# Two-layer graph convolution with layer norm: tiles of 125 nodes, one-hots for eight panes at a time, edges gathered from the inputs, early x products

### What is the reference?

```python
def sage_conv(x, edge_index, Wl, bl, Wr):
    src, dst = (edge_index[0], edge_index[1])
    agg = jax.ops.segment_sum(x[src], dst, num_segments=N_NODES)
    cnt = jax.ops.segment_sum(ones, dst, num_segments=N_NODES)
    agg = agg / jnp.maximum(cnt, 1.0)[:, None]
    return agg @ Wl.T + bl + x @ Wr.T

h = jax.nn.relu(sage_conv(x, edge_index, W1l, b1l, W1r))       # 256 -> 512
out = sage_conv(h, edge_index, W2l, b2l, W2r)                  # 512 -> 256
result = layernorm(x + out)                                    # no affine
```

### What does the change do?

- A tile is 125 nodes (25 tiles exactly), a full strip 500 columns, the last strip 125.
- A pane is 5 targets with one chunk of 128 edges, a window four panes. A chunk's edges are fetched straight from `dst` and `src`, by two indirect DMAs per group of up to 100 panes; a first indirect fetch of 32 edges per pane and group finds where each pane's edges begin. The DRAM table of edge rows is gone.
- VectorE makes the one-hots of sources and keys for eight panes in two instructions; before, one for four chunks of sources, one small one for targets, and one per chunk for keys.
- For strips 0 to 3 the product x W1r is made ahead of the first layer ("early x"), stored by ScalarE, and added to the aggregate's product by VectorE; ScalarE applies bias and relu to that.
- Strip 0 has no quarters any more: its A is run whole, after its windows. The low parts of x are made by VectorE, not GpSimd.
- Degrees come from a one-hot of targets and small matmuls, and are inverted per node and then spread; z and residual lie in two DRAM tensors; loads and stores of 125 rows go as 120 + 5.
- The last stage uses all eight banks in turn, without a hardware loop.

```diff
-    PANE, PPW = 8, 2
-    CH = 2
-    CPW = CH * PPW
-    SB = 512
+    T = N // ST
+    SB = TPS * T
+    PANE = 5
+    WPN = 4
+    BATCH = 2
+    SLOTS = BATCH * WPN
+    CAP = P
+    HOIST = 4
...
+            def fetch(to, ap, index, landed):
+                G.indirect_dma_start(to, None, ap.rearrange("(e o) -> e o", o=1),
+                                     bass.IndirectOffsetOnAxis(index, 0)).then_inc(landed, 16)
+            def gather(g):
...
+                fetch(chunk_dst[0:GS, :], dst, chunk_index[0:GS, g:g + 1], gathered)
+                fetch(chunk_src[0:GS, :], src, chunk_index[0:GS, g:g + 1], gathered)
...
-            def window_hots(b, k, first=False):
...
-                V.tensor_tensor(hot_src[:, k % 2], iota_src, src_.broadcast_to([P, P, CPW]), ALU.is_equal)
...
-                for j in range(CPW):
-                    V.tensor_scalar(hot_key[:, (k % 2) * CPW + j, 0:KEYS], iota_key,
-                                    slot_key[:, k * CPW + j:k * CPW + j + 1], None, ALU.is_equal)\
-                        .then_inc(hot_ready, 1)
+            def hot_batch(b, i):
...
+                V.tensor_tensor(shaped(hot_src[:, at % 2, :, 0:n]), pattern(iota_src, P), shaped(src_), ALU.is_equal)
...
+                V.tensor_tensor(shaped(hot_key[:, at % 2, :, 0:n]), pattern(iota_key, KEYS), shaped(key_),
+                                ALU.is_equal).then_inc(hot_ready, 1)
...
+            def join_hidden(s, m):
+
+                dve.wait_ge(h_summed, s * HT + m + 1)
...
+                V.tensor_tensor(hT[:, m, :], bank[HID[m % 2]][:, 0:SB], early_x[s][:, m, :], ALU.add)\
+                    .then_inc(h_joined, 1)
...
+            def sum_early(s, m):
...
+                for k in range(FT):
+                    ins = mm(bank[HID[m % 2]][:, 0:SB], w1T[:, FT + k, m * P:(m + 1) * P], early_xT[:, s % 2, k, :],
+                             k == 0, k == FT - 1)
+                ins.then_inc(early_summed, 1)
...
             def sum_window(b, k):
...
+                for u in range(panes_in(b, k)):
+                    j = k % BATCH * WPN + u
+                    ins = mm(bank[BUILT[at % 2]][:, u * KEYS:(u + 1) * KEYS], hot_src[:, batch % 2, :, j],
+                             hot_key[:, batch % 2, :, j])
+                ins.then_inc(window_summed, 1)
```

More of the change, by code:

```diff
@@ L150, in bass_sage_resnorm @@
         y = take(TPS * D).rearrange("p (n f) -> p n f", f=D)
+        take = carve(xs.rearrange("p n f -> p (n f)"))
+        all_keys, all_srcs = take(EC), take(EC)
+        take = carve(xs.rearrange("p n f -> p (n f)"))
+        column_sums = take(SB)
         def split_weights(words):
@@ L155, in split_weights, with areas @@
                     words[:, 2 * FT * H:].rearrange("p (m o) -> p m o", o=2 * D))
[L157 to L164, removed]
+        def areas(first, last):
+            return counts[:, first * STRIP:last * STRIP].bitcast(fp32)
+        take = carve(areas(2, 4))
@@ L171, in bass_sage_resnorm @@
-        k_win, k_dst, k_tile, k_src, k_sum = (take(EC, i32) for _ in range(5))
+        early_xT = take(2 * FT * SB).rearrange("p (b k c) -> p b k c", b=2, c=SB)
+        early_x.append(w1_in.rearrange("p k m f -> p (k m f)")[:, 0:HT * SB].rearrange("p (m c) -> p m c", c=SB))
+        take = carve(areas(5, 6))
+        weights_first = take(WW)
+        early_x.append(take(HT * SB).rearrange("p (m c) -> p m c", c=SB))
+        weights_later = areas(1, 2)[:, 0:WW]
+        take = carve(areas(1, 2))
@@ L172, in bass_sage_resnorm @@
+        starts_below = take(TR * NG * GS // 2, fp16).rearrange("p (t w) -> p t w", t=TR)
+        pane_start = take(NG * GS // 2, fp16)
+        near = take(NG * ROW, i32).rearrange("p (g e) -> p g e", e=ROW)
+        near_below = take(NG * ROW).rearrange("p (g e) -> p g e", e=ROW)
+        dst_i, dst_next = take(EC, i32), take(EC, i32)
         disorder = take(EC)
         first_dst = take(TR)
-        pane_start = take((NPANE + 2) // 2, fp16)[:, 0:NPANE + 1]
-        take = carve(counts[:, 2 * STRIP:2 * STRIP * 2].bitcast(fp32))
@@ L177, in bass_sage_resnorm @@
[L177 to L186, removed]
+        base_row, base_edge, near_count, first_edge = take(NG), take(NG), take(NG), take(NG + 1)
+        near_index = take(NG, u32)
@@ L187, in bass_sage_resnorm @@
+        last_pane = take(GS)
+        pane_edges, pane_over, pane_most = take(NG), take(NG), take(1)
+        take = carve(areas(1, 2))
+        src_all, dst_all = take(EC, i32), take(EC, i32)
+        all_rough, all_tile = take(EC), take(EC)
+        take = carve(areas(0, 1))
         hT = take(HT * SB).rearrange("p (m c) -> p m c", c=SB)
@@ new lines, in window_at, with batch_at, windows_through, xs_of @@
+        def window_at(b, k):
+            return b * WPS + k
+        def batch_at(b, i):
+            return sum(batches_in(a) for a in range(b)) + i
+        def windows_through(batch):
+            done = 0
+            for b in range(NG):
+                for i in range(batches_in(b)):
+                    done += min(BATCH, windows_in(b) - i * BATCH)
+                    if batch_at(b, i) == batch:
+                        return done
+            raise ValueError(batch)
+        def xs_of(s):
+            return y if s == NFULL else xs
@@ new lines, in turns_before, with first_plan @@
+        def turns_before(s, build):
+            return FT * (max(s - HOIST, 0) if build else s)
+        def first_plan():
+            plan = [("C", 0), ("T", 0), ("T", 1), ("X", (0, 0)), ("X", (0, 1)), ("U", (0, 0)), ("U", (0, 1)),
+                    ("R", 0), ("U", (0, 2)), ("U", (0, 3)), ("W", 0), ("W", 1), ("G", 0), ("T", 2), ("W", 2), ("T", 3),
+                    ("W", 3)]
+            made = 4
+            rest = []
+            for s in range(1, HOIST):
+                rest += [("X", (s, 0)), ("X", (s, 1))] + [("U", (s, m)) for m in range(HT)]
+            rest += [("T", k) for k in range(4, WBANKS)]
+            after = {3: [("M", 0)], 4: [("P", 0)], 5: [("D", 0)], 7: [("O", 0), ("S", 0)], 9: [("S", 1)],
+                     11: [("S", 2)], 13: [("S", 3)], 15: [("S", 4)], len(rest) - 1: [("R", 1)]}
+            for i, piece in enumerate(rest):
+                plan.append(piece)
+                plan += after.get(i, [])
+                until = 4 + (WPS - 4) * max(i - 2, 0) // (len(rest) - 3)
+                plan += [("W", k) for k in range(made, until)]
+                made = until
+            return plan + [("W", k) for k in range(made, WPS)] + [("G", 1)]
@@ new lines, in bass_sage_resnorm, with turn_at, step_plan @@
+        FIRST = first_plan()
+        TURNS = [(what, n) for what, n in FIRST if what in "TX"]
+        def turn_at(what, n):
+            return TURNS.index((what, n))
+        def step_plan(s, build):
+            tiles, _ = tiles_of(s)
+            weight = 0.25 if s == NFULL else 1.0
+            early = build and s < HOIST
+            pieces = []
+            for t in range(ST):
+                pieces.append(("A", t, 0.86 * weight))
+                if t == 3:
+                    pieces.append(("B", 0, 0.8 * weight))
+                if not early and t in ((23, 24) if s == 0 else (12, 15)):
+                    pieces.append(("X", 0 if t in (12, 23) else 1, 0.6 * weight))
+                if build and s + 2 < NG:
+                    if t == 6:
+                        pieces.append(("R", s + 2, 0.3))
+                    if t == 20:
+                        pieces.append(("G", s + 2, 0.3))
+            pieces.append(("F", 0, 0.0))
+            halves = (1,) if early else (0, 1)
+            pieces += [("H", (m, half), 1.7 * weight) for m in range(HT) for half in halves]
+            pieces += [("Z", (n, half), 1.75) for n in range(tiles) for half in range(2)]
+            built = windows_in(s + 1) if build else 0
+            total = sum(time for what, _, time in pieces if s < NFULL - 1 or what in "ABRG")
+            lead = 2.0
+            plan, made, spent = [], 0, 0.0
@@ new lines, in load_xs, with step @@
+            def load_xs(s):
+                tiles, _ = tiles_of(s)
+                sprayed(xs_of(s)[:, 0:tiles, :], node_rows(x, s * SB, tiles), last_x_in if s == NFULL else xs_in)
+            def step(s, build):
+                tiles, _ = tiles_of(s)
+                if s == 1 and build:
+                    sp.wait_ge(window_stored, 2 * WPS)
+                    spill(1)
+                if 0 < s < NFULL:
+                    sp.wait_ge(r_stored, s * 32)
+                    load_xs(s)
+                if s == NFULL - 1:
+                    if build:
+                        sp.wait_ge(window_stored, NWIN)
+                    load_xs(NFULL)
+                if s == 1:
+                    sp.wait_ge(early_out[1], 16)
+                    sp.wait_ge(agg_summed, 2)
+                    sp.wait_ge(w_stored, 16)
+                    sp.dma_start(weights_later, wT_dram).then_inc(w_back, 16)
+                if s == NFULL:
+                    prefetch_z()
```

(211 more changed lines are left out.)

1359 lines of the change are left out of this document (565 added, 794 removed).

### What did one profiled run look like?

How to read it: one execution, slowest core, us unless ns; L and a number is a source line. 1 busy time by engine, 2 the same in 40 slices (tenths; PEclk the granted TensorE clock), 3 DMA queues, 4 the chain that set the end, 5 groups by cost and what they waited for, 6 DMA issues and landing times.

```text
span 631.4 us, 9930 instructions
## 1 busy us (share of the span) xinstructions
PE 564.5 (89%) x3021; PEld 305.4 (48%) x3021; DVE 400.2 (63%) x1523; ACT 188.3 (30%) x549; POOL 66.5 (11%) x61
## 2 busy tenths in 40 slices
PE   2035899899989998999989999999997999999996
PEld 0013887455645464555645465545444444444442
DVE  6769999898876697568777697761022326333333
ACT  0025543352324232432333233411103303221111
POOL 6324400300030004000300010001000000000000
PEclk9555999899999999999999999999999899999999
DMA  4530414005230110002000200020013772111110
GB/s 140 181 113 0 140 41 208 9 18 204 88 143 8 60 34 9 1 26 75 7 1 17 83 0 0 17 83 4 0 49 110 269 301 86 65 50 46 45 51 33
DMA packets 28160, 44.44 MB, mean 70 GB/s; under 512 B 2855, under 2 KB 26266, under 8 KB 27354
## 3 DMA queue, kind: packets, MB, share of 16 engines
q1 hardware_dynamic: 25098, 40.94, 18.2%
q10 hardware_dynamic: 2128, 2.10, 1.1%
q0 software_dynamic: 896, 0.92, 0.8%
HBM read 25.24 MB, written 18.71 MB: 70 GB/s over the span
## 4 chain that ended last, share of the span: by engine, by line
PE 77%; DVE 4%; issue 2%; ACT 1%; DVEq 0%
PE bank L1134 76%; DVE work L762 1%; PE bank L1253 1%; DVE work L757 1%; ACT counts L1056 0%; DVE xs L820 0%; DVE counts L806 0%; ACT work L1119 0%; DVE work L759 0%; DVE work L791 0%; DVE zmax L817 0%; ACT parts L990 0%; DVE work L931 0%; DVE parts L900 0%; DVE work L934 0%
## 5 line engine op out<-in xcount | busy, mean ns | idle before, releaser
L1134 PE MATMUL bank<-counts 128*128 128x512 f32 (+2 forms) x424 | 190.4, 581 | 4.6 <-DVE counts L806 4.6
L762 DVE TENSOR_SCALAR work<-work 128x200 f16<-128x200 f16 x784 | 171.2, 282 | 3.4 <-issue 3.4
L1012 ACT CAST counts<-bank 128x400 f16<-128x400 f32 (+1 forms) x196 | 96.0, 493 | 194.6 <-PE bank L1134 194.4
L1134 PE MATMUL bank<-counts,parts 128*128 128x128 f16 (+3 forms) x1000 | 150.0, 297 | 2.5 <-DVE xs L820 2.5
L1134 PE MATMUL bank<-parts,counts 128*128 128x512 f16 (+1 forms) x625 | 138.2, 384 | 1.4 <-DVE parts L900 1.4
L1134 PE MATMUL bank<-work 128*128 128x208 f16 x784 | 108.1, 261 | 23.6 <-DVE work L762 23.1
L1134 PEld LDWEIGHTS bank<-work 128*128 128x128 f16 x784 | 79.4, 113 | 91.5 <-DVE work L762 40.6
L757 DVE TENSOR_TENSOR work<-work 128x512 f16<-128x512 f16 x196 | 88.8, 453 | 48.1 <-PE bank L1134 45.8
L1134 PEld LDWEIGHTS bank<-counts 128*128 128x128 f32 (+1 forms) x424 | 72.5, 192 | 61.5 <-issue 54.0
L1134 PEld LDWEIGHTS bank<-counts,parts 128*128 128x128 f16 x1000 | 75.9, 99 | 50.4 <-issue 3.5
L1134 PEld LDWEIGHTS bank<-parts,counts 128*128 128x128 f16 (+2 forms) x625 | 61.7, 99 | 77.5 <-issue 5.5
(11 more groups left out here) (102 smaller groups left out, 232.4 us busy)
## 6 DMA issues: line engine op xcount, KB each, us to landing
counts_strips<-counts SPq DMA_DIRECT2D x2, 3200.0 KB, 10.9
counts<-counts_strips SPq DMA_DIRECT2D x1, 6400.0 KB, 20.6
counts<-in_x SPq DMA_DIRECT2D x2, 1536.0 KB, 6.8
xs<-in_x SPq DMA_DIRECT2D x6, 512.0 KB, 3.3
z_and_residual<-counts SPq DMA_DIRECT2D x24, 128.0 KB, 1.7
z_and_residual<-xs SPq DMA_DIRECT2D x6, 512.0 KB
work<-z_and_residual SPq DMA_DIRECT2D x24, 128.0 KB, 2.1
out_dram<-work SPq DMA_DIRECT2D x24, 128.0 KB, 1.7
```

The lines of the kernel that those rows point to most:

```text
L762: V.tensor_scalar(hot_key[:, (k % 2) * CPW + j, 0:KEYS], iota_key, slot_key[:, k * CPW + j:k * CPW + j + 1], None, ALU.is_equal)\
L1012: A.copy(where[:, :, bass.ds(w * WIN, WIN)].rearrange("p t (u c) -> p t u c", c=PANE), windows(bank[BUILT[b]]))
L1134: return T.matmul(o, a, b, start=start, stop=stop)
```

### How fast was the old version?

| what | value |
|---|---|
| time, median of 3 | 632.67 us |
| the profiled execution | 633.55 us, span 631.4 us |
| PE (TensorE matmuls) busy | 564.5 us (89%), 3021 instructions |
| DVE (VectorE) busy | 400.2 us (63%) |
| ACT (ScalarE) busy | 188.3 us (30%) |
| POOL (GpSimd) busy | 66.5 us (11%) |
| granted TensorE clock, mean | 0.953 of full speed |
| the chain that ended last | PE 77%, DVE 4%, issue 2%, ACT 1% |

### What happened to the run time?

The rebuilt kernel takes 682.95 us (680.78 to 686.57) against 632.73 us for the kernel before in the same session: the ratio is 1.080 (95% interval 1.075 to 1.084), so it is slower by 50 us.

What follows compares the result with a forecast made beforehand. TensorE was taken to bound the kernel from about 95 us on, VectorE before. 632.7 - 56 (strips) - 8 (head) - 2 (last stage) + 3 (stalls) = 570 us, 80% between 553 and 592.

Steps and rivals of the forecast that it cites:

- TensorE bounds the kernel: Whole kernel: TensorE is the limit from about 95 us on, busy 62.6 of 65 us in a middle strip; VectorE before that.
- Window products at 90 to 120 ns, 5 us less per strip: Matmuls building the count matrix: 132 ns each before, 100 narrower ones at 90 to 120 ns after, about 5 us less per strip.
- Half of H (the hidden products of a strip) gone, 9.5 us with its transposes, in strips 1 to 3: Strips 1 to 3: 8 matmuls of 1.0 us and transposes go, some 9.5 us of the 16 us less forecast per strip.
- The head 8 us shorter, strip 0 even: Head: one-hots fall from 40 to 24 us per strip, early products limit the gain to 8 us; strip 0 gains nothing.
- One-hots in 26 instructions of 0.9 us: VectorE in the head: one-hots cost about 40 us per strip before, 24 us after in 26 instructions of some 0.9 us.
- the rival named for a slower outcome: VectorE: wide one-hots at half rate, 2 us each, bound every strip at 67 us; about 645 us; slower overall given 0.03.
- 3 us of new stalls from the addition before relu: Strips: the addition on VectorE between H and relu should cost some 3 us of new stalls.

### Why was the prediction wrong?

The main cause of the 50 us: the window products, the matmuls that build the count matrix from one-hots, read their streamed operand with 16 bytes from one column to the next, and then cost 1.78 ns a column instead of 0.43. In the kernel after, 625 of them took 222 ns each, 139 us in all; in the kernel before, 784 took 89 ns each, 70 us. With the distance halved to 8 bytes, and nothing else changed, a product took 114 ns and the kernel 615.8 us, 67 us less than 682.95 and 17 us less than before. With the key one-hots of the kernel before spread to 16 bytes, and nothing else in its program changed, its products went from 89 to 365 ns and its time from 633 to 854 us; VectorE's writes of those one-hots slowed as well, but behind the head, where TensorE set the pace, the products alone make about 171 of the 177 us that were added there.

Point by point:

- **"TensorE bounds the kernel."** Right: it was busy for 92% of the time after, and VectorE, with 166 us less to do, waited 175 us for it before its one-hots of sources.
- **Window products at 90 to 120 ns, 5 us less per strip.** The prediction took the products before for 132 ns each and expected 90 to 120 ns after. This is the step that failed, twice over. The price after was 222 ns. The prediction thought of wider strides, but only for the weights. Those turned out to cost no time here: with weights 16 bytes apart and keys side by side the product took 60 to 75 ns, and with side-by-side weights and spread keys it still took 220. It priced the streamed operand by its number of columns alone. And the price before was misread: 15.8 us of busy time over 120 products gave 132 ns, but a group's busy time counts the overlap of each four with the matmul behind them. Start to start they cost 89 ns. A strip's windows went from 32 x 0.36 = 11.4 us to 25 x 0.89 = 22.3 us, plus 11 us where minus 5 was forecast; with the head and the last strip's windows the whole is plus 69 us. The 5 us had never been there to win: at the 114 ns of keys 8 bytes apart, inside the range expected, a strip's windows take 11.4 us, as before.
- **Half of H (the hidden products of a strip) gone, 9.5 us with its transposes, in strips 1 to 3.** The mechanism was right and the size a little high, for the same reason: 1.0 us a matmul by busy time, 0.87 us by starts, so 7 us and 0.9 us of transposes. With keys 8 bytes apart, strips 1 and 2 took 58 us each from first hidden product to first hidden product, where they had taken 67 and 69 us: 9 to 11 us less, where 16 us was forecast. Without early products that kernel took 10.9 us more.
- **The head 8 us shorter, strip 0 even.** Wrong. Strip 0's first hidden product came 30 us later (138.9 for 108.8 us). With the keys at 8 bytes it came 19 us later, without the branch as well 10 us later. The early products took 16 us of the head; the prediction had seen them there, and on their account had halved the 16 us that it expected to save on one-hots, which was far too little. A gap of 8 us at the branch to the fallback path (the code for unsorted or crowded edges) now stood between head and A (the sum of x over strip 0's count matrix): leaving the branch and its code out gave 12.0 us. Before, that branch stood ahead of the first windows, where TensorE stood still for 8.7 us, a wait that the trace puts down to the fetched edges; that it hid the branch there is read from this and was not tested. This gap the prediction had not noticed at all. It had also let strip 0's A cost nothing beyond what its H saved; what the whole A costs was not measured by itself.
- **One-hots in 26 instructions of 0.9 us.** Better than forecast: medians of 0.69 and 0.67 us, and VectorE's busy time fell from 400 to 234 us. So the rival named for a slower outcome, one-hots at half the rate, 2 us each, did not happen. The kernel became slower on the other side, at the reader of the same layout.
- **3 us of new stalls from the addition before relu.** Not visible as a wait: TensorE's waits for the scaled sums come to 4.8 us, much as before (4.6 us), and no wait of it is put down to the addition.

The sum goes together like this: 632.7 us before, plus 69 us for the window products, and 19 us gained by all the rest, gives 682.95 us. The 19 us are what is left over and were not measured as one; the 12 us lost at the branch are already taken off them. By place, 30 us of the loss lie ahead of strip 0's first hidden product and 17 us between it and the last stage (378.6 to 395.4 us). With the keys 8 bytes apart these two become plus 19 and minus 38 us, where minus 8 and minus 53 were forecast.

The Trainium skill, page "SBUF — State Buffer", section "Door 1: The DMA port swizzle (why `[64,N]` ≈ `[32,N]`)", says that SBUF is read in lines of 16 bytes, that two accesses per line are needed for the full rate, and that a step onto a new line costs extra. The runs agree with it in kind: one element per 16 bytes was the slowest, 4.1 times the side-by-side price per column, and VectorE, which slowed from 674 to 4460 ns when each element it wrote went to another line, kept its 673 ns with runs of four. They differ in degree for the streamed operand: two elements per 16 bytes were not free but took 0.91 ns a column against 0.43, and the stride of 8 bf16 elements that the skill's page calls free (16 bytes) cost the factor 4. The measurement decides here. As an estimate, both spread prices fit 1.8 ns for each new line of 16 bytes (1.78 for one column, 0.91 for each of two); by it keys 4 bytes apart would take 0.45 ns a column, which no run tests. The weights don't show the penalty in the time: at 16 bytes apart one load of them took 145 ns, against 110 ns side by side, yet the products followed each other in 60 to 75 ns.

### What carries over to other kernels?

When a new layout lets the writer do more per instruction, price it at the reader too, and for the streamed operand of a matmul by the bytes between neighbouring columns: here 0.43 ns a column side by side, 0.91 at 8 bytes, 1.75 to 1.78 at 16. Look for a blocked layout that serves both: here runs of four elements kept VectorE's write at 0.67 us and gave back 67 us, while keys fully side by side made VectorE the limit and the kernel slower still (727 us). Take the price of a pipelined instruction from the distance of starts in the timeline, not from a group's busy time, and look at where a branch falls: here, between head and the next stage of the bounding engine, it and the code behind it cost 12 us.

### What did the hardware show that was not expected?

- VectorE's writes were at least as sensitive as TensorE's reads: 1000 fp16 elements took 674 ns in runs and 4460 ns scattered 250 bytes apart; 1024 took 4706 ns scattered 256 bytes apart. A distance of 16 bytes was already enough: in the kernel before, 200 elements took 266 ns side by side and 819 ns at 16 bytes.
- The weights of a matmul were not, in the time: at 16 bytes apart a load took 145 ns where it took 110 ns side by side, and four products still fitted in 0.24 to 0.30 us.
- The branch stall does not explain the low clock at the start of strip 0's A. The granted clock was 0.50 (1.2 GHz) from 99.2 to 103.4 us after TensorE had stood idle for 8 us, but also 0.53 from 84.8 to 91.0 us without the branch, with 2.8 us idle before it. What lowers it there stays open.
